# Light weights folded during the attention rounds and reloaded at the transition, with early loads and transposes moved

**Profile.** The page is one execution under the profiler, slowest core; times in us unless marked ns, Lnnn a source line. Parts: engine busy times, 40 slices in busy tenths (PEclk is TensorE's granted clock), DMA queues, the critical chain, the costliest instruction groups (busy, mean ns, idle before and its releaser), DMA issues.

```text
span 890.3 us, 15249 instructions; the slowest of 8 cores (883.2 to 890.3 us)
## 1 busy us (share of the span) xinstructions
PE 747.4 (84%) x4600; PEld 372.2 (42%) x4674; DVE 504.6 (57%) x1362; ACT 418.3 (47%) x802; POOL 85.5 (10%) x140
## 2 busy tenths in 40 slices
PE   0755858899999999999568988679999999999995
PEld 0732434454555555544233333234444444444442
DVE  3337748778777788999868898886410201000010
ACT  1132246777878887777655566445134200233000
POOL 7021000001000000000101111101220001000001
PEclk9998889999999999999979899899999999999998
DMA  8999996227999800000512555443899412200113
GB/s 155 173 158 179 233 232 163 96 82 136 106 107 108 109 1 13 25 25 25 179 36 114 200 221 212 156 189 143 195 207 162 99 24 28 44 1 1 24 24 47
DMA packets 39729, 98.59 MB, mean 111 GB/s; under 512 B 5473, under 2 KB 5729, under 8 KB 39650
## 3 DMA queue, kind: packets, MB, share of 16 engines
q0 software_dynamic: 23328, 52.70, 37.9%
q1 hardware_dynamic: 16130, 44.90, 13.9%
q10 hardware_dynamic: 192, 0.02, 0.0%
HBM read 104.14 MB, written 39.85 MB: 162 GB/s over the span
## 4 chain that ended last, share of the span: by engine, by line
PE 61%; issue 10%; another core or an unknown queue 9%; DVE 9%; ACT 4%; DMA 4%; SPq 1%; DVEq 1%; ACTq 0%; POOLq 0%
PE pX L1414 6%; PE pCR L1414 6%; PE pVA L1233 5%; PE pVB L1235 5%; PE pCR L1277 5%; PE pX L1277 5%; DMA x<-x_in 4%; PE pVB L1430 3%; PE pCB L1430 3%; PE pCA L1429 3%; PE pVA L1429 3%; ACT ob L532 3%; PE pX L1351 2%; PE pT L1339 1%
## 5 line engine op out<-in xcount | busy, mean ns | idle before, releaser
L1235 PE MATMUL pVB<-WVb,hT 128*128 128x512 bf16 x256 | 98.6, 385 | 0.7 <-issue 0.6
L1233 PE MATMUL pVA<-WVb,hT 128*128 128x512 bf16 x252 | 97.1, 385 | 0.3 <-DVE big L1018 0.3
L1277 PE MATMUL pX<-OWb,ob 128*128 128x512 bf16 x256 | 64.3, 391 | 10.0 <-DVE OWb L916 8.4
L1170 DVE TENSOR_TENSOR h<-pVA,Rb 128x512 f32<-128x512 f32 x4 | 2.8, 692 | 108.9 <-PE pVB L1432 108.9
L1277 PE MATMUL pCR<-OWb,ob 128*128 128x512 bf16 x256 | 61.6, 384 | 0.0
L1414 PE MATMUL pX<-OWb,x 128*128 128x512 bf16 x253 | 60.3, 379 | 0.2
L1414 PE MATMUL pCR<-OWb,x 128*128 128x512 bf16 x249 | 59.8, 379 | 0.4
L661 ACT ACTIVATE WVb<-pX,hcol 128x512 bf16<-128x512 f32 x16 | 11.0, 688 | 89.8 <-PE pX L1414 89.8
L532 ACT ACTIVATE ob<-pX,bvF 128x128 bf16<-128x128 f32 x128 | 36.5, 368 | 25.9 <-PE pX L1261 25.9
L1277 PEld LDWEIGHTS pX<-OWb,ob 128*128 128x128 bf16 x256 | 25.1, 99 | 44.0 <-issue 16.3
L624 ACT COPY OWb<-pT 128x1024 bf16<-128x1024 bf16 x32 | 32.3, 1010 | 20.8 <-PE pT L1339 17.9
(11 more groups left out here) (338 smaller groups left out, 1787.7 us busy)
## 6 DMA issues: line engine op xcount, KB each, us to landing
x<-x_in SPq DMA_DIRECT2D x32, 512.0 KB, 10.8
y<-x SPq DMA_DIRECT2D x32, 512.0 KB, 3.6
x<-wmod POOLq DMA_DIRECT2D x24, 512.0 KB, 50.4
d_hw<-hw POOLq DMA_DIRECT2D x4, 2048.0 KB, 52.8
x<-d_hw POOLq DMA_DIRECT2D x4, 2048.0 KB, 11.3
x<-hw POOLq DMA_DIRECT2D x4, 2048.0 KB, 37.5
d_h<-ob SPq DMA_DIRECT2D x20, 256.0 KB, 2.1
WVb<-WV POOLq DMA_DIRECT2D x4, 512.0 KB, 41.3
```

Source lines behind the costliest of these rows:

```text
L1233: e.matmul(T["pVA"], T["hT"][:, j * 128:(j + 1) * 128], T["WVb"][:, j * 1024: j * 1024 + 512], start=(j == 0), stop=(j == 7))
L1235: m = e.matmul(T["pVB"], T["hT"][:, j * 128:(j + 1) * 128], T["WVb"][:, j * 1024 + 512: (j + 1) * 1024], start=(j == 0), stop=(j == 7))
L1277: m = e.matmul(T[bank], T["outT"][:, j * 128:(j + 1) * 128], T["OWb"][:, j * 1024 + half * 512: j * 1024 + half * 512 + 512], start=(j == ...
```

**Starting point.**

| | before |
|---|---|
| time, median of 3 runs (lowest to highest) | 891.04 us (891.03 to 892.4) |
| profiled execution, its own time / span of its slowest core | 891.82 us / 890.3 us |
| spans of the eight cores | 883.2 to 890.3 us |
| busy PE / DVE / ACT / POOL | 747.4 (84%) / 504.6 (57%) / 418.3 (47%) / 85.5 us (10%) |

**Computes.**

```python
mod = (_silu(c) @ wmod).reshape(B, 6, 1, -1)
sa, ca, ga, sb, cb, gb = (mod[:, i] for i in range(6))
ga = (2 * (ga >= 0) - 1) * jnp.maximum(jnp.abs(ga), 0.25)
gb = (2 * (gb >= 0) - 1) * jnp.maximum(jnp.abs(gb), 0.25)
h = _layernorm(x) * (1 + ca) + sa
x = x + ga * attn(h)      # 16 heads, width 64: a running sum over tokens, weighted by
                          # exp(h @ k1 + p1), exp(h @ k2), exp(h @ k3); num / den @ output_weight
h = _layernorm(x) * (1 + cb) + sb
x = x + gb * ffn(h)
# ffn: light MLP 1024 -> 512 -> 1024 (gelu) for every token, plus a heavy MLP
# 1024 -> 4096 -> 1024 for the 1024 tokens with the highest routing score;
# the scores come from 50 steps of coordinate descent on h @ routing_token
```

**Patch.**

- The light matrices go into a region of x that holds no chunk yet, right after the gb weights. VectorE multiplies them by gamma and 2 gb in rounds 11 to 15, they are stored to DRAM (with the folded bias and the gain row), and the finished matrices are reloaded at the transition. The multiplication of before at the transition is gone.
- x chunks 2 and 3 are loaded only once the gating weights (`wga`) have landed; their statistics move into round 1. Chunks 27 to 31 are loaded only once the folded matrices are stored.
- ScalarE's row sums of chunks 12 to 14 come one round later (that of chunk 12 stood at the end of round 3 and now stands in round 4), and so do the squares of chunks 12 to 14; the first scores, which stood four in a row in round 5, are spread over rounds 5 and later. The scale row moves to the end of its round, the gain row comes in quarters in rounds 8 to 10.
- The first four light transposes get a PSUM bank each and stand ahead of the last output projection; VectorE copies out one of them. The first eight chunks of the second LayerNorm begin in round 22 instead of 23. 27 instead of 36 routing steps stand ahead of the light loop.
- The gain row is reloaded from DRAM for the heavy output, which applies the factor 2 itself. The cast of the heavy matrix no longer waits for all of x.

```diff
 NPRE = 8
-PRE_AT = 23
+PRE_AT = 22
 NBN = 12
 NGRP = NCH // 4
-ROWS = ((0, 4), (4, 6), (6, 8)) + tuple((n, n + 4) for n in range(8, NCH, 4))
+ROWS = ((0, 2), (2, 4), (4, 6), (6, 8)) + tuple((n, n + 4) for n in range(8, NCH, 4))
 GROUP_OF = tuple(g for g, (a, b) in enumerate(ROWS) for _ in range(a, b))
...
     d("d_h", [N, D], BF16, kind="Internal")
-    d("d_lw1", [D, DL], BF16, kind="Internal")
-    d("d_lw2", [DL, D], BF16, kind="Internal")
+    d("d_lw", [128, 8192], BF16, kind="Internal")
+    d("d_lb", [1, D], BF16, kind="Internal")
+    d("d_gb", [128, D], kind="Internal")
     d("d_hw1", [D, DH], BF16, kind="Internal")
...
@@ -213,6 +216,7 @@
     T["w1ps"] = (T["pX"], T["pCR"])
     T["w2ps"] = ((T["pVA"], T["pVB"]), (T["pCA"], T["pCB"]))
     T["tps"] = (T["pT"], T["pTOT"].bitcast(BF16))
+    T["ltp"] = (T["pT"], T["pTOT"].bitcast(BF16), T["pVA"].bitcast(BF16), T["pVB"].bitcast(BF16))
 
     p1s, p2s = T["p1s"], T["p2s"]
@@ -275,7 +279,10 @@
     e.dma_start(T["trigp"], T["trigF"]).then_inc(S["consts_sp"], 16)
     e.dma_start(T["v_rr"], T["c_rrow"]).then_inc(S["consts_sp"], 16)
     e.dma_start(T["v_ncr"], T["c_ncrow"]).then_inc(S["consts_sp"], 16)
-    for c in range(4):
+    for c in range(2):
+        load_x(c)
+    e.wait_ge(S["wga"], 64)
+    for c in range(2, 4):
         load_x(c)
     e.wait_ge(S["ow1"], 16)
...
+    e.dma_start(T["hcol"], T["lghgF"]).then_inc(S["rt_lg"], 16)
     e.wait_ge(S["mod_mm"], 6)
+    load_x(NEARLY + 8)
     e.wait_ge(S["folded"], 8)
-    for c in range(NEARLY + 8, NCH - 1):
+    load_x(NEARLY + 9)
+    e.wait_ge(S["gbb"], 1)
+    e.dma_start(T["lb2f"], T["lb2"]).then_inc(S["lb2"], 16)
+    e.wait_ge(S["lwf"], 13)
+    e.dma_start(T["d_lw"], T["lwb"]).then_inc(S["lst"], 16)
+    e.dma_start(T["d_lb"], T["lbb"]).then_inc(S["lst"], 16)
+    e.dma_start(T["d_gb"], T["h2x"]).then_inc(S["lst"], 16)
+    e.wait_ge(S["lst"], 48)
+    for c in range(NEARLY + 10, NCH):
         load_x(c)
-    e.wait_ge(S["gbb"], 2)
-    load_x(NCH - 1)
-    e.dma_start(T["hcol"], T["lghgF"]).then_inc(S["rt_lg"], 16)
+
     def spill(n):
...
         else:
             e.wait_ge(S["l_tp"], n - 3)
         e.wait_ge(S[f"sp{n % 4}"], 16 * (n // 4 + 1))
         e.dma_start(T["hl"][n % 4], T["d_h"][n * 128:(n + 1) * 128, :]).then_inc(S[f"rl{n % 4}"], 16)
 
-    for n in range(NPRE):
+    for n in range(NPRE - 1):
         spill(n)
-    for n in range(4):
+    reload(0)
+    reload(1)
+    spill(NPRE - 1)
+    reload(3)
+    reload(2)
+    for n in range(4, NPRE):
         reload(n)
-    e.wait_ge(S["s1"], NCH)
-    e.wait_ge(S["sq2"], NCH)
-    e.dma_start(T["lb2f"], T["lb2"]).then_inc(S["lb2"], 16)
+    e.wait_ge(S["o_b"], NCH)
+    e.dma_start(T["lb2gb"], T["d_lb"]).then_inc(S["lb2"], 16)
+    e.wait_ge(S["kk_d"], NCH)
     e.dma_start(T["lists"], T["c_lists"]).then_inc(S["jsh"], 16)
     e.dma_start(T["jsh"], T["c_jsh"]).then_inc(S["jsh"], 16)
-
-    for n in range(4, NPRE):
-        reload(n)
+    e.wait_ge(S["es"], 1)
+    for q in range(4):
+        e.dma_start(T["es32"][:, q * 32:(q + 1) * 32], T["es"][q * 32:(q + 1) * 32, :]).then_inc(S["es32"], 16)
+    e.wait_ge(S["s1"], NCH)
+    e.dma_start(T["GBb2"], T["d_gb"]).then_inc(S["gbl"], 16)
+
     for c in range(NCH):
         if NPRE <= c + 8 < NCH:
             spill(c + 8)
@@ -370,12 +393,13 @@
     load_mod("sb", 3)
     e.wait_ge(S["ga_mm"], 2)
     load_mod("gb", 5)
-    for k in range(NXS):
-        e.wait_ge(S["x", k], 16 * (NCH // NXS))
+    e.wait_ge(S["mod_mm"], 6)
+    e.dma_start(T["lwb"][:, 0:4096].rearrange("p (s o) -> p s o", s=8),
+                T["lw1"].rearrange("(s p) o -> p s o", p=128)).then_inc(S["lw1"], 16)
+    e.dma_start(T["lwb"][:, 4096:8192].rearrange("p (s o) -> p s o", s=4),
+                T["lw2"].rearrange("(s p) o -> p s o", p=128)).then_inc(S["lw2"], 16)
     for p in range(4):
         e.dma_start(T["d_hw1"][p * 256:(p + 1) * 256, :], T["hw1"][p * 256:(p + 1) * 256, :], max_dma_last_dim=CAST_RUN).then_inc(S["cast1"], 16)
-    e.dma_start(T["d_lw1"], T["lw1"], max_dma_last_dim=CAST_RUN).then_inc(S["cast2"], 16)
-    e.dma_start(T["d_lw2"], T["lw2"], max_dma_last_dim=CAST_RUN).then_inc(S["cast2"], 16)
 
...
     e.wait_ge(S["vals"], NCH)
-    e.wait_ge(S["cast2"], 32)
-    e.dma_start(T["v_lw1b"].rearrange("p (s o) -> p s o", s=8),
-                T["d_lw1"].rearrange("(s p) o -> p s o", p=128)).then_inc(S["lw1"], 16)
-    e.dma_start(T["v_lw2b"].rearrange("p (s o) -> p s o", s=4),
-                T["d_lw2"].rearrange("(s p) o -> p s o", p=128)).then_inc(S["lw2"], 16)
+    e.wait_ge(S["lst"], 48)
+    e.dma_start(T["v_lw1b"], T["d_lw"][:, 0:4096]).then_inc(S["lw1"], 16)
 
     e.wait_ge(S["car"], NCH - 1)
     e.wait_ge(S["cum"], NCH)
     e.dma_start(T["onesqb"], T["c_usq"][:, 0:128]).then_inc(S["usq"], 16)
     e.dma_start(T["usqb"], T["c_usq"][:, 128:256]).then_inc(S["usq"], 16)
+    e.wait_ge(S["rl1"], 16)
+    e.dma_start(T["v_lw2b"], T["d_lw"][:, 4096:8192]).then_inc(S["lw2"], 16)
     for n in range(NPRE, NCH):
         inv_norm(n)
...
@@ -575,6 +606,11 @@
         exps(c)
         if c in RSTD_AT:
             first_rstd(RSTD_AT[c])
+        if c == 1:
+            for half, bank in enumerate(("pX", "pCR")):
+                e.wait_ge(S["ga_mm"], half + 1)
+                e.copy(T["v_GAb"][:, half * 512:(half + 1) * 512], T[bank]).then_inc(S["ga_ev"], 1)
+            first_rstd(1)
         late = PRE_AT < c <= PRE_AT + NPRE
         if c + 1 < NCH:
             normed(c + 1)
@@ -584,58 +620,50 @@
             second_var(c - 3)
         if c == 20:
             second_rstd(0)
-        if c == 1:
-            for half, bank in enumerate(("pX", "pCR")):
-                e.wait_ge(S["ga_mm"], half + 1)
-                e.copy(T["v_GAb"][:, half * 512:(half + 1) * 512], T[bank]).then_inc(S["ga_ev"], 1)
         if c > 0:
             heads_out(c - 1)
         if late:
             norm_scale(c - PRE_AT - 1)
         if c + 1 < NCH:
             turned(c + 1)
+        for n in SQUARES_AT[c]:
+            row_squares(n, sum(map(len, SUMS_AT[:c])))
+        for n in SUMS_AT[c]:
+            row_sum(n, sum(map(len, SQUARES_AT[:c + 1])))
         if late:
             second_var(c - 3)
-        if NBN <= c + 8 < NCH:
-            row_squares(c + 8)
-        if NBN <= c + 9 < NCH:
-            row_sum(c + 9)
         if MOD_AT <= c < MOD_AT + 6:
             mod_copy(c - MOD_AT)
+    def stage_h(c):
+        g, t = c // 4, c % 4
+        e.wait_ge(S["l_tp"], c + 1)
+        if c == 0:
+            e.wait_ge(S["o_b"], NCH)
+        if g >= 2:
+            e.wait_ge(S["l_w1"], 4 * (g - 1))
+        e.copy(T["hTg"][g % 2].rearrange("p (k n) -> p k n", k=8)[:, :, t * 128:(t + 1) * 128],
+               T["ltp"][c if c < 4 else 0].rearrange("p (k n) -> p k n", k=8)).then_inc(S["l_hT"], 1)
+
     second_var(NCH - 3)
     heads_out(NCH - 1)
     second_var(NCH - 2)
+    for c in range(3):
+        stage_h(c)
     second_var(NCH - 1)
     second_rstd(1)
-    e.wait_ge(S["s1"], NCH)
-    e.wait_ge(S["gbb"], 2)
-    e.activation(T["GBb2"], T["h2x"], AF.Copy, scale=2.0).then_inc(S["gb_ev"], 1)
     e.wait_ge(S["es_in"], 1)
     e.activation(T["es"], T["tF"], AF.Exp).then_inc(S["es"], 1)
-    e.wait_ge(S["es"], 1)
-    for q in range(4):
-        e.dma_start(T["es32"][:, q * 32:(q + 1) * 32], T["es"][q * 32:(q + 1) * 32, :]).then_inc(S["es32"], 16)
-
-    def stage_h(c):
-        g, t = c // 4, c % 4
-        e.wait_ge(S["l_tp"], c + 1)
-        if g >= 2:
-            e.wait_ge(S["l_w1"], 4 * (g - 1))
-        e.copy(T["hTg"][g % 2].rearrange("p (k n) -> p k n", k=8)[:, :, t * 128:(t + 1) * 128],
-               T["pT"].rearrange("p (k n) -> p k n", k=8)).then_inc(S["l_hT"], 1)
 
     def light_gelu(g, b):
         e.wait_ge(S["l_w1"], 4 * g + b + 1)
         if g >= 2:
             e.wait_ge(S["l_w2"], 4 * (g - 1))
         if g == 1:
-            e.wait_ge(S["lb2g"], 1)
+            e.wait_ge(S["s1"], NCH)
         e.activation(T["gTl"][g % 2][:, b * 512:(b + 1) * 512], T["w1ps"][b % 2], AF.Gelu,
                      bias=T["lb1c"][:, b:b + 1]).then_inc(S["l_gel"], 1)
 
     e.wait_ge(S["rt_lg"], 32)
-    for c in range(4):
-        stage_h(c)
     light_gelu(0, 0)
     light_gelu(0, 1)
     stage_h(4)
...
 STATS_AT = [[], [], [4, 5], [6, 7], [8, 9], [10, 11]] + [[] for _ in range(6, NCH)]
-RSTD_AT = {3: 1, 4: 2, 6: 3}
-for _g in range(4, len(ROWS)):
-    RSTD_AT[4 * (_g - 2)] = _g
-
-PRE_POPS = 36
+EARLY_SHIFT = (3,)
+RSTD_AT = {3: 2, 4: 3, 6: 4}
+for _g in range(5, len(ROWS)):
+    RSTD_AT[4 * (_g - 3)] = _g
+
+SCORE_AT = [[] for _ in range(NCH)]
+for _n in range(NCH - 2):
+    SCORE_AT[max(_n + 2, MOD_AT + 2 + (_n + 1) // 2)].append(_n)
+SUMS_AT = [[], [], [], [], [12], [13], [14, 15]] + [[c + 9] if c + 9 < NCH else [] for c in range(7, NCH)]
+SQUARES_AT = [[], [], [], [], [], [12], [13], [14, 15]] + [[c + 8] if c + 8 < NCH else [] for c in range(8, NCH)]
+
+GAIN_AT = {8: (0, 1), 9: (2,), 10: (3,)}
+
+FOLD_AT = 11
```

(156 more changed lines are left out.)

**Predicted.** It took TensorE's first-round waits (7.3 us gate, 8.4 us output-weight fold), the 15.8 us transition gap and VectorE's 8 us light fold as bounds; 9 + 6 - 1.5 = 13.5 us less gave 877.5 us, range 866 to 888.

**Outcome.** The edit cost 1.2% of the run time.

| | before | after |
|---|---|---|
| time, median of four executions each | 891.4 us | 903.28 us |
| ratio to before, 95% interval | 1 | 1.0121 (1.0098 to 1.0144) |
| profiled execution: time / span of its slowest core | 891.82 / 890.3 us | 904.91 / 903.3 us |
| spans of the eight cores | 883.2 to 890.3 us | 890.2 to 903.3 us |

One execution of after, at 977.78 us, had all four cores of one die at a granted clock of 0.82 to 0.84; it is left out of the ratio but stands in the median, which for the other three is 901.66 us.

What follows compares the result with a forecast made beforehand.

Steps and rivals of the forecast that it cites:

- 9 us less at the transition: Last projection to light MLP: the 15.8 us gap shrinks to about 5 us, less 1.5 us of transposes moved ahead.
- 6 us less in the first rounds: First rounds: chunk 12's row sum a round later, about 10 us, covers TensorE's 7.3 us gate wait; counted as 6.
- 1.5 us more for added work: 1 us for the fold in rounds 11 to 15, 0.5 us for one more round with second LayerNorm work.
- The start was counted at zero: Start-up: chunks 2 and 3 yield to the gating weights, but output weights still end round 1's wait; gain zero.
- its strongest way to be wrong: Chunks 2 and 3 stall rounds 1 and 2, chunks 27 to 31 arrive late: two 10 us stalls, 897 us; slower 0.08.
- Transposes ahead of the projection were counted at 1.5 us: Transition: about 1.5 us of transposes move ahead of the last projection, subtracted within the 9 us.
- the other half of what the prediction named as its danger: Rounds 18 and on: chunks 27 to 31, held for the stored matrices and sharing DMA with the heavy cast, arrive late.

**Why the prediction was wrong.**

Forecast were 13.5 us less, from three terms: 9 us less at the transition, 6 us less in the first rounds and 1.5 us more for added work. Measured were 1.2% more, some 11 us (ratio 1.0121, 1.0098 to 1.0144). The marks used below are ScalarE's copies of the turned (transposed) chunks, one in each round. In the mean of the cores the kernel took 9.3 us more up to the copy of chunk 2, 10.2 less from there to that of chunk 8, 9.3 more to that of chunk 31, and 1.3 more from there to the end.

**The main cause.** Two waits on DMA that the change puts ahead of work on TensorE's path. Round 1 waits for x chunks 2 and 3, which are issued only once the gating weights have landed; and the last output projection waits behind a light transpose whose chunk is still being reloaded. With the load alone put back to the start the ratio was 1.0073, with the projection alone put back ahead of the transposes 1.0058, and with both put back 0.9986 (0.9959 to 1.0013): the two account for all of the slowdown. With them gone the forecast gain is still missing, by the terms below.

**The start was counted at zero.** The prediction argued that the output weights end the wait in round 1 anyway, so that chunks 2 and 3 could come later. TensorE's 8.4 us of waiting there are for the folded output weights, and the step took their landing to be what ends it. But VectorE waits for no output weights' DMA in either trace; TensorE waits there for VectorE's own work, first the gain, then the fold. With the change VectorE stood 8.2 us for chunk 2 and 1.9 us for chunk 3 ahead of that work, so the new wait was added to the old one instead of hiding beneath it. Between the copies of turned chunks 1 and 2 the mean of the cores went from 14.7 to 27.3 us; the start up to the first of them took 3.3 us less. With the chunks issued at the start again this stretch took 17.3 us, and 2.3 of the 3.3 us were gone. The 2.6 us over the 14.7 of before are a second thing counted at nothing: the statistics of the two chunks, about 3.2 us on VectorE, now stand ahead of the gain and the fold. That is read from the trace; no run moved them back. The wait for chunks 2 and 3 the prediction had named, at 10 us, as half of its strongest way to be wrong, and had given being slower a chance of 8%.

**Transposes ahead of the projection were counted at 1.5 us.** That is their own time on TensorE. The step left out what they wait for. Before, the last projection stood ahead of all transposes, so no reload could hold it: two of the four were on their way while it ran, and two were issued only as it ended. Now the third, issued at 436.4 us on the slowest core, lands at 447.4 us beside 2 MB of light matrices, whose reloads were issued at 432.4 and 435.9 us; that these made it late is read from the trace, and no run moved them. TensorE waited 7.6 us (5.6 in the mean of the cores), and the projection's first half then ran at the lower clock, 3.44 us instead of 1.89. From the last copy of a turned chunk to the last residual it took 26.8 instead of 18.9 us. With only two transposes ahead it took 18.4 us and the ratio was 1.0053, with none ahead 18.2 us and 1.0058: standing ahead costs nothing measurable for the two whose chunks are there.

**The 9 us of the transition were read at the wrong place.** They were counted at the start of the light MLP, though the prediction itself said that the routing steps pace the light loop. These begin after the last residual, the scores and a small exchange through DMA. In the changed kernel the light MLP began 4.5 us sooner after the last copy of a turned chunk than before (29.9 against 34.4 us), the routing steps 3.0 us later (36.6 against 33.6), and the heavy MLP no sooner (230.9 against 230.5). From the first routing step to the heavy MLP it took 196.8 us before and 193.7 to 195.2 us in the changed kernel and all variants of it. With the projection put back first, routing begins 29.0 us after the last copy of a turned chunk, before 33.6: 4.6 us gained, and 2.7 us behind it in the loop, 7.3 in all. The fold's 8 us on VectorE (440.4 to 448.2 us) had stood ahead of the first step, but the exchange of the scores through DMA, issued from 440.9 to 443.5 us and 2.1 us in landing, ran beneath it; without the fold VectorE waits about 1.5 us for that exchange ahead of its first step. And VectorE's copy of the fourth turned chunk, put ahead of the last score, waits for the reload too: 2.1 to 2.8 us in the mean of the cores in the four variants whose projection stands ahead of that transpose. The prediction had no term for that, and no run moved this copy.

**The row sum of chunk 12 was counted right, and more came with it.** Between the copies of chunks 2 and 5 the mean fell by 5.6 us, where 6 were counted; the 7.3 us wait for the gate is gone. Not counted were 4.6 us between the copies of chunks 5 and 8. There, before, VectorE ran the scale row and then four scores in a row (151.8 to 157.2 us), and TensorE waited 2.9 us right behind the first, at 148.4 us, and 1.5 us behind the second, at 159.3 us. The change moves the one to the end of its round and spreads the others. Which gave how much is read from these waits; no run put either back.

**Added work was counted at 1.5 us and took 5.0.** Between the copies of chunks 8 and 24, without the new stall, the rounds take 1.4 + 2.1 + 0.5 + 1.7 = 5.7 us longer, and 0.7 us come back by chunk 31. The rounds with the fold, 11 to 15, are the 2.1; those with the spread scores and the quarters of the gain row are ahead of them (1.4), those in which the second LayerNorm now begins behind them (1.7). VectorE busy 110.5 of 140 us beside TensorE's 131.1 in the kernel before was taken to mean that there was room for it. That core has 975 matmuls on record there; five of the eight show TensorE busy 135.1 us, three of them with 1000 or 1001. And VectorE's work is in TensorE's loop, round by round: with 8 us more on it over these 140 us (118.9), rounds 11 to 15 grew from 10.1 to 10.5 us each. That the single parts are these causes is read from where the rounds grew; no run took one of them away alone.

**The late chunk 27**, loaded only once the folded matrices are stored, is the other half of what the prediction named as its danger. Rounds 19 and 20 took 4.3 us more in the mean of the cores, and ScalarE waited 6.2 us for the chunk on the slowest. The stall is real, by the store of 25.1 us beside the cast, and with the cast held back the store took at most 7.7 us and the stall was gone. Yet the time did not follow (with the cast alone held back 1.0116 against 1.0121, with it held back beside the other two 0.9981 against 0.9986). The cast is then still running when the first chunks of the second LayerNorm are stored, and ScalarE waits for such a store (2.8 us). Beside the other two edits that gives back 1.6 of the 1.7 us saved. Alone it gives back 1.8 of 4.3 us; where the rest went is not shown, and the interval (1.0078 to 1.0153) has room for it.

**What stays open.** With both main waits put back the kernel is level with the one before in the time of its slowest core, 888.88 against 889.39 us. Its cores are shorter in the mean, 881.7 against 884.6 us (medians of 10 and 19 executions on one chip), but they lie further apart: from 876.5 to 887.3 us, where those of before lie from 881.4 to 887.8. So most of what is gained on the mean core does not reach the slowest one; why the cores spread is not shown. The profiled executions, 879.2 against 886.3 us in the mean, show more than that because they come from different chips and the one of the variant is the shortest of its ten. The heavy MLP takes 0.8 to 1.8 us longer in all variants; this was not looked into.

**What to carry to other kernels.**

When work is moved ahead of something on the critical path, price what it waits for and not only its own duration: here 1.5 us of transposes brought 7.6 us of reload with them, and a load issued one step later made round 1 wait 10 us. A reload's landing time has to be taken at the load that the DMA engines will then have, with everything else that the change sends at the same moment. And a gain at a stage's first instruction counts only if that is what paces the stage; here it was the first routing step, on another engine.

**What was not expected of the hardware.**

A 256 KB reload took 11.0 us from issue to landing beside the light matrices, where the smallest such time of that buffer in the same stretch was 2.5 us. A store of 2.5 MB took 25.1 us beside a running cast of another queue, and its successor was issued after 7.7 us without one. A wait on DMA is also paid in clock: after 12.9 us of waiting, a matmul of 512 columns took 0.63 us, against 0.38 us at the full clock (timeline of after, TensorE):

```profile
88.36 1.01 PE L1276 MATMUL pT<-idb,hbf 128*128 128x128 bf16 x8 [12.89 <-ACT hbf L516]
89.16 0.63 PE L1326 MATMUL pCA<-cvt,Ub 128*128 128x512 bf16 x1
```
